# Layer norms from accumulated sums, no clipping, and own instruction lists for the first and last half batch

## The chip, the cores and the metric

The kernel runs on one core of a Trainium2 chip. The core has five engines, each with its own queue of instructions: TensorE (PE; its weight loads are PEld), VectorE (DVE), ScalarE (ACT), GpSimd (POOL) and SyncE (SP, here for loads and stores). The metric is the device time of one execution in microseconds.

## The reference

Four batches of 512 tokens of width 512 go through four residual blocks; a layer norm without gain or bias stands in front of each.

```
x = x + smoothquant_ffn(layernorm(x), gate_up = fside, down = ctx)
    # int8-like: x/s and w*s scaled per row by max/127, round, clip to +-127, matmul, rescale; silu(gate)*up between
h = layernorm(x); x = x + h + scatter_add(top-512 tokens: sigmoid(score) * (gelu(h @ w1 + b1) @ w2 + b2))
    # all 512 tokens are chosen, so it is an ordinary gated feed-forward block
x = x + ssm(ctx, z = layernorm(x))
    # u = silu(conv(in_proj(ctx))); per channel and state: s = s*exp(delta*A) + delta*u*B; y = sum(s*C) + D*u; y*silu(z)
x = x + softmax mixture of 8 low-rank maps(layernorm(x))
```

Rounding is to the nearest integer. A row is divided by its own largest magnitude over 127 first, so the rounded values lie within 127 but for the rounding of the division.

## The kernel before

Everything of one batch lies in SBUF: tokens are 4 tiles of 128 partitions by 512 (`xs`), channels of the scan likewise. The scan over 512 steps is 64 slots (16 states by 4 channel tiles). A slot is: ScalarE's `decay` (exp of delta times A, into PSUM, L620), GpSimd's product du*B into a ring of 8 buffers (L463, three slots ahead), VectorE's scan instruction (L1170), VectorE's product with C (L1164, its C row spread by TensorE into PSUM, L828, once in four slots), and GpSimd's add into y (L490). The scan of a batch is spread over the block work: slots 0 to 31 run beside the quantized block of the same batch, slots 32 to 63 beside its feed-forward block.

Order is written by hand: `ORDER` holds for each engine a list of (stage, piece) pairs, made with `pieces((stage, first, count), ...)`. `LATE` says which pieces belong to the batch before. `walk` runs the list without the late pieces for batch 0, then the whole list three times (batch b and the late pieces of b-1), then the late pieces alone for batch 3. So the first and the last half batch have the order of the full round with pieces left out; `ONCE` marks the weights' preparation, which only the first has. That preparation loads the fp32 weights, splits them into two fp16 parts on ScalarE and GpSimd (L505, L523 to L527, L1089), and stores w1's parts to memory, from which `w1a` and `w1b` bring them.

The four layer norms are q (in front of the quantized block), f (feed-forward), z (the gate of the scan's output) and x (the mixture). Each has VectorE's `bn_stats` and `bn_aggr` per token tile (L1107, L1110), GpSimd's small steps `inv_std` (minus mean, variance plus eps, power -0.5, product; L441 to L446), and ScalarE's pass that applies them (L542, for z the Silu of L533, for the kept residual L550).

In the quantized block `smooth1`/`smooth2` get the column scales, `quant1`/`quant2` on VectorE multiply by them, take the row maxima and the scales (pieces 0 to 2), ScalarE's `round1`/`round2` scale a row and add 1.5*2^23 (L675), VectorE clips (pieces 3 and 4, L1253), TensorE transposes, and ScalarE subtracts the constant again (L658). `down` rescales into `xn` (L1291) and adds that to x (L1294). `route` adds the feed-forward result (L1309), `y_add` the scan's (L1153), after `y_gate` (L1132) has multiplied y by the silu.

ScalarE keeps one table of functions at a time; a change stands in the profile as ACT_TABLE_LOAD on the line of the function that needs it.

## Time and profile before

| | |
|---|---|
| median of 3 runs | 1094.67 us (1094.27 to 1096.11) |
| the profiled execution | 1096.68 us, span 1094.9 us |
| TensorE's granted clock, mean | 0.84 of full speed |
| busy: TensorE, VectorE, ScalarE, GpSimd | 827.3, 850.7, 639.3, 769.3 us |
| table loads of ScalarE | 110 of 1.283 us |

The span runs from the first to the last instruction of one profiled execution; the rest of its time lies around it. Busy time is the sum over the span and says nothing of which engine is waited for where.

### The profile page before, as it was taken

To read this page: it belongs to the slowest core of one execution; us is meant where nothing else is said; L and a number is where in the kernel's file an instruction comes from. 1 tells how busy PE (TensorE), PEld (TensorE's weight loads), DVE (VectorE), ACT (ScalarE), POOL (GpSimd) and SP (SyncE) were. 2 spreads that over 40 slices of the span, in tenths; PEclk is the share of its full clock that TensorE was granted. 3 is DMA by queue.
4 is the path that set the end of the run, shared out by engine and by line. 5 is a ranking of instruction groups with operands and counts; after the bars stand their busy time and mean duration, and the time that the engine had idled before them with its cause. 6 is when DMAs were issued, how large, how long until landed. Compare 5 with 4: busy or idle time off the path is not lost.

```text
span 1094.9 us, 12026 instructions
## 1 busy us (share of the span) xinstructions
PE 827.3 (76%) x3916; PEld 491.0 (45%) x3916; DVE 850.7 (78%) x1061; ACT 639.3 (58%) x890; POOL 769.3 (70%) x671
## 2 busy tenths in 40 slices
PE   5501534999966985999867966999858948999397
PEld 2201323745443544645443535545434527564253
DVE  5668898788599898788599898789599898775511
ACT  2637544969755445969646447878746347876220
POOL 1057877979966577979956569979956569997300
PEclk9655656999977896999977997999977987999779
DMA  8404802512030044403030045312021044320001
GB/s 237 155 10 120 303 23 83 164 39 79 19 116 20 20 159 147 161 35 89 10 116 19 20 173 175 125 38 79 21 104 30 11 173 151 110 87 10 0 1 38
DMA packets 52521, 94.97 MB, mean 87 GB/s; under 512 B 9302, under 2 KB 20090, under 8 KB 51947
## 3 DMA queue, kind: packets, MB, share of 16 engines
q1 hardware_dynamic: 43114, 77.29, 20.6%
q10 hardware_dynamic: 9344, 16.91, 5.2%
q8 instruction: 31, 0.51, 0.2%
q14 instruction: 32, 0.25, 0.1%
HBM read 85.67 MB, written 8.52 MB: 86 GB/s over the span
## 4 chain that ended last, share of the span: by engine, by line
PE 45%; DVE 22%; ACT 16%; issue 9%; POOL 6%; SPq 1%; DMA 0%; DVEq 0%; ACTq 0%; POOLq 0%
PE main L787 16%; PE main L960 15%; DVE ring L1170 4%; PE main L735 3%; ACT L719 3%; ACT fq L719 3%; ACT dA L620 3%; PE main L803 3%; DVE ring L1164 2%; PE main L1008 2%; DVE rm L1242 2%; ACT L620 2%; PE main L988 1%; POOL ring L463 1%; POOL y L490 1%
## 5 line engine op out<-in xcount | busy, mean ns | idle before, releaser
L490 POOL TENSOR_TENSOR y<-y,ring 128x512 f32<-128x512 f32 x256 | 338.3, 1324 | 52.0 <-DVE ring L1164 51.7
L1170 DVE TENSOR_TENSOR_SCAN ring<-dA,ring 128x512 f32<-128x512 f32 x256 | 311.2, 1216 | 56.1 <-ACT dA L620 49.9
L463 POOL TENSOR_TENSOR ring<-du,Bs 128x512 f32<-128x512 f32 x256 | 331.2, 1295 | 24.6 <-DMA Bs<-b_rows 24.6
L620 ACT ACTIVATE dA<-delta,A_c 128x512 f32<-128x512 f32 x256 | 172.2, 687 | 158.0 <-DVE ring L1170 155.8
L960 PE MATMUL main<-late,fq 128*128 128x512 f32 x512 | 229.9, 603 | 0.0
L1164 DVE TENSOR_TENSOR ring<-ring,bcC 128x512 f32<-128x512 f32 x256 | 170.3, 665 | 62.2 <-PE bcC L828 62.1
L787 PE MATMUL main<-hb,w_r 128*128 128x256 f16 x1536 | 184.0, 281 | 18.1 <-ACT fq L719 12.2
L787 PEld LDWEIGHTS main<-hb,w_r 128*128 128x128 f16 x1536 | 153.6, 101 | 52.3 <-issue 28.4
L960 PEld LDWEIGHTS main<-late,fq 128*128 128x128 f32 x512 | 98.8, 194 | 115.9 <-issue 114.9
L828 PE MATMUL bcC<-bc,pick 96*128 96x512 bf16 x64 | 27.2, 425 | 55.8 <-DVE ring L1164 55.6
L620 ACT ACT_TABLE_LOAD x51 | 65.4, 1283 | 3.1 <-DVE up_by L1082 2.2
L719 ACT ACTIVATE fq<-main,vecs,down_by 128x256 f32<-128x256 f32 x128 | 63.1, 564 | 5.1 <-PE main L787 4.6
L454 POOL TENSOR_TENSOR sq<-rt,half_c 128x4 f32<-128x4 f32 (+1 forms) x8 | 6.9, 860 | 74.8 <-DVE rt L1223 45.5
L1008 PE MATMUL main<-UT,late 128*128 128x512 f32 x128 | 56.9, 592 | 0.0
L787 PE MATMUL main<-late,W_hl 128*128 128x512 f16 x192 | 51.0, 431 | 5.7 <-DVE late L1096 5.7
L719 ACT ACT_TABLE_LOAD x40 | 51.3, 1283 | 4.4 <-PE main L787 3.8
L787 PE MATMUL main<-V_hl,late 128*128 128x512 f16 x192 | 51.7, 427 | 0.0
L735 PE MATMUL main<-ident,late 128*128 128x128 f32 x136 | 26.4, 346 | 30.5 <-ACT late L542 25.1
L471 POOL TENSOR_TENSOR xn<-xn,du 128x512 f32<-128x512 f32 x16 | 20.3, 1266 | 38.7 <-ACT xn L602 38.7
L1125 DVE SCALAR_TENSOR_TENSOR delta<-main,conv_c,delta 128x511 f32<-128x511 f32 (+2 forms) x48 | 35.4, 748 | 9.2 <-ACT delta L565 8.0
L735 PEld LDWEIGHTS main<-ident,late 128*128 128x128 f32 x136 | 21.7, 181 | 37.8 <-ACT late L542 26.3
L787 PEld LDWEIGHTS main<-late,W_hl 128*128 128x128 f16 x192 | 20.5, 108 | 35.4 <-issue 11.3
(216 smaller groups left out, 1213.6 us busy)
## 6 DMA issues: line engine op xcount, KB each, us to landing
w_r<-w_parts SPq DMA_DIRECT2D x64, 512.0 KB, 4.0
late<-in_L_ffn_w_dram SPq DMA_DIRECT2D x5, 4096.0 KB, 14.4
Bs<-b_rows ACTq DMA_DIRECT2D x64, 256.0 KB, 3.4
x<-in_x_dram SPq DMA_DIRECT2D x4, 1024.0 KB, 6.3
fq<-in_fside_BxS2xS_dram SPq DMA_DIRECT2D x4, 1024.0 KB, 5.4
out_dram<-x SPq DMA_DIRECT2D x4, 1024.0 KB, 4.7
c_sb<-in_ctx_dram SPq DMA_DIRECT2D x4, 512.0 KB, 5.7
w_parts<-w_r SPq DMA_DIRECT2D x4, 512.0 KB, 4.5
```

What stands on the lines that cost most here:

```text
L463: nc.gpsimd.tensor_tensor(ring[:, i % RING, :], du[b % 2][:, e, :], Bs[:, n % 2, :], ALU.mult).then_inc(sems["dbu"], 1)
L490: nc.gpsimd.tensor_tensor(y[b % 2][:, e, :], y[b % 2][:, e, :], ring[:, i % RING, :], ALU.add).then_inc(sems["ysum"], 1)
L620: nc.scalar.activation(dA[:, i % 2, :], delta[b % 2][:, e, :], ACT.Exp, scale=A_c[:, e, n:n + 1]).then_inc(sems["exp"], 1)
L719: nc.scalar.activation(gT[:, f, :], src, ACT.Gelu_apprx_tanh, bias=b1_c[:, f:f + 1], scale=down_by[:, 0:1]).then_inc(sems[f"up{h}_a"], 1)
L735: return nc.tensor.transpose(dst, src, ident[0:src.shape[0], 0:src.shape[0]])
L787: m = nc.tensor.matmul(bank, left(a, k), right(c, k), start=(k == 0 and n == 0), stop=(k == DK - 1 and n == 2))
L803: m = nc.tensor.matmul(bank, in_T[:, k, e * P:(e + 1) * P], ctxT[:, k, :], start=(k == 0), stop=(k == CK - 1))
L960: m = nc.tensor.matmul(bank, gT[:, f, i * P:(i + 1) * P], w2_sb[:, f, :], start=False, stop=(f == FK - 1))
L1008: m = nc.tensor.matmul(bank, vxT[:, i, j * P:(j + 1) * P], UT[:, j, :], start=(j == 0), stop=(j == T - 1))
L1125: nc.vector.scalar_tensor_tensor(delta[b % 2][:, e, s:L], bank[:, 0:L - s], conv_c[:, e, TAPS - 1 - s:TAPS - s], delta[b % 2][:, e, s:L], ...
L1164: nc.vector.tensor_tensor(r, r, bcC[:], ALU.mult).then_inc(sems["cmul"], 1)
L1170: nc.vector.tensor_tensor_scan(r, dA[:, i % 2, :], r, 0.0, ALU.mult, ALU.add).then_inc(sems["scan"], 1)
```

## The change

- `ORDER_FIRST` and `ORDER_LAST` are lists of their own for the first and the last half batch; `ORDER` stays for the three full rounds, with new places for most pieces. `ONCE` is no longer used.
- The layer norms f, z and x no longer use `bn_stats`. The VectorE instruction that makes the new x also writes its row sum (`accum_out`): `down` (now four scalar_tensor_tensor adds, one per token tile), `route` and `y_add` (now scalar_tensor_tensor). ScalarE then makes minus the mean with a Copy of one column and the sum of squared differences with a Square over the tile that writes its row sum (`sq_f`, `sq_z`, `sq_x`; the tile it writes is not used). GpSimd's step has three small operations instead of four. q stays as it is.
- The clips are gone; TensorE's transposes wait for ScalarE's rounding.

The lists are cut to those of which the text speaks.

```diff
+ORDER_FIRST = {
+    "sp": pieces(("load", 0, 3), ("load_w", 0, 3), ("w1a", 0, 4), ("load_w2", 0, 1)),
+    "pool": pieces(("ln_q", 0, 1), ("soft", 0, 4), ("scan_go", 0, 3), ("scan", 0, 1), ("smooth1", 0, 1), ("weights", 0, 1),
...
+    "act": pieces(("ctx_t", 0, 1), ("in_proj", 0, 1), ("conv", 0, 1), ("x_proj", 0, 1), ("dt_proj", 0, 1), ("soft", 0, 1),
+        ("cast_go", 0, 2), ("norm_q", 0, 1), ("y_init", 0, 1), ("scan_go", 0, 1), ("scan", 0, 1), ("weights", 0, 1), ("scan", 1, 1),
+        ("round1", 0, 1), ("scan", 2, 2), ("quant1", 0, 1), ("scan", 4, 2), ("round1", 1, 1), ("scan", 6, 2), ("quant1", 1, 1),
+        ("scan", 8, 1), ("quant1", 2, 1), ("silu", 0, 1), ("scan", 9, 3), ("round2", 0, 1), ("scan", 12, 1), ("quant2", 0, 1),
+        ("scan", 13, 2), ("round2", 1, 1), ("scan", 15, 1), ("quant2", 1, 1), ("scan", 16, 1), ("quant2", 2, 1), ("scan", 17, 1),
...
+    "dve": pieces(("ln_q", 0, 1), ("in_proj", 0, 1), ("ctx_max", 0, 1), ("x_proj", 0, 1), ("weights", 0, 2), ("soft", 0, 1),
+        ("weights", 2, 2), ("cmax1", 0, 1), ("weights", 4, 1), ("scan", 0, 1), ("cmax1", 1, 1), ("smooth1", 0, 1), ("quant1", 0, 1),
+        ("scan", 1, 1), ("quant1", 1, 2), ("scan", 2, 7), ("gateup", 0, 1), ("scan", 9, 1), ("silu", 0, 1), ("cmax2", 0, 1),
+        ("weights", 5, 1), ("smooth2", 0, 1), ("scan", 10, 2), ("quant2", 0, 3), ("scan", 12, 6), ("down", 0, 1), ("scan", 18, 4),
+        ("ln_f", 1, 1), ("scan", 22, 10)),
+}
...
 ORDER = {
-    "act": pieces(("scan", 32, 3), ("gelu0", 6, 1), ("scan", 35, 3), ("gelu0", 7, 1), ("ctx_t", 0, 1), ("scan", 38, 4), ("keep", 0, 1),
-        ("scan", 42, 4), ("in_proj", 0, 1), ("conv", 0, 1), ("scan", 46, 1), ("gelu1", 0, 1), ("scan", 47, 3), ("gelu1", 1, 1),
-        ("scan", 50, 1), ("x_proj", 0, 1), ("scan", 51, 2), ("gelu1", 2, 3), ("scan", 53, 2), ("dt_proj", 0, 1), ("scan", 55, 1),
-        ("soft", 0, 1), ("gelu1", 5, 1), ("scan", 56, 1), ("gelu1", 6, 2), ("cast_go", 0, 1), ("scan", 57, 3), ("norm_q", 0, 1),
-        ("scan", 60, 1), ("gate_z", 0, 1), ("scan", 61, 2), ("gate_z", 1, 1), ("y_init", 0, 1), ("scan_go", 0, 1), ("weights", 0, 1),
-        ("scan", 0, 1), ("norm_x", 0, 1), ("xt_x", 0, 1), ("cast_go", 1, 1), ("scan", 1, 2), ("round1", 0, 1), ("scan", 3, 3),
-        ("relu", 0, 2), ("round1", 1, 1), ("quant1", 0, 1), ("scan", 6, 3), ("quant1", 1, 1), ("relu", 2, 1), ("quant1", 2, 1),
-        ("scan", 9, 1), ("relu", 3, 1), ("scan", 10, 1), ("silu", 0, 1), ("scan", 11, 1), ("mix", 0, 1), ("vt", 0, 2), ("scan", 12, 2),
-        ("vt", 2, 1), ("scan", 14, 1), ("vt", 3, 1), ("round2", 0, 1), ("scan", 15, 1), ("round2", 1, 1), ("scan", 16, 1),
-        ("quant2", 0, 1), ("scan", 17, 1), ("quant2", 1, 2), ("scan", 18, 3), ("norm_f", 0, 1), ("scan", 21, 1), ("ln_f", 0, 1),
-        ("scan", 22, 4), ("gelu0", 0, 1), ("scan", 26, 2), ("ln_f", 1, 1), ("scan", 28, 1), ("gelu0", 1, 2), ("scan", 29, 3),
-        ("gelu0", 3, 3)),
...
+    "act": pieces(("scan", 32, 4), ("ctx_t", 0, 1), ("gelu0", 6, 2), ("scan", 36, 5), ("keep", 0, 1), ("scan", 41, 4),
+        ("in_proj", 0, 1), ("scan", 45, 1), ("conv", 0, 1), ("scan", 46, 2), ("gelu1", 0, 2), ("scan", 48, 4), ("x_proj", 0, 1),
+        ("scan", 52, 1), ("gelu1", 2, 3), ("scan", 53, 1), ("dt_proj", 0, 1), ("scan", 54, 2), ("soft", 0, 1), ("gelu1", 5, 2),
+        ("sq_z", 0, 1), ("gelu1", 7, 1), ("sq_z", 1, 1), ("scan", 56, 3), ("cast_go", 0, 1), ("scan", 59, 1), ("norm_q", 0, 1),
+        ("scan", 60, 2), ("sq_z", 2, 1), ("scan", 62, 1), ("scan_go", 0, 1), ("sq_z", 3, 1), ("gate_z", 0, 2), ("scan", 0, 1),
+        ("y_init", 0, 1), ("sq_x", 0, 2), ("scan", 1, 1), ("sq_x", 2, 2), ("cast_go", 1, 1), ("norm_x", 0, 1), ("xt_x", 0, 1),
+        ("round1", 0, 1), ("scan", 2, 2), ("relu", 0, 1), ("scan", 4, 1), ("round1", 1, 1), ("scan", 5, 1), ("relu", 1, 1),
+        ("scan", 6, 2), ("quant1", 0, 1), ("scan", 8, 1), ("quant1", 1, 2), ("relu", 2, 2), ("scan", 9, 1), ("silu", 0, 1),
+        ("scan", 10, 1), ("mix", 0, 1), ("scan", 11, 2), ("vt", 0, 1), ("scan", 13, 1), ("vt", 1, 2), ("scan", 14, 2), ("vt", 3, 1),
+        ("round2", 0, 1), ("scan", 16, 1), ("round2", 1, 1), ("scan", 17, 1), ("quant2", 0, 1), ("scan", 18, 1), ("quant2", 1, 1),
+        ("scan", 19, 1), ("quant2", 2, 1), ("sq_f", 0, 4), ("scan", 20, 3), ("norm_f", 0, 1), ("scan", 23, 1), ("ln_f", 0, 1),
+        ("scan", 24, 3), ("gelu0", 0, 1), ("scan", 27, 1), ("gelu0", 1, 3), ("ln_f", 1, 1), ("scan", 28, 3), ("gelu0", 4, 1),
+        ("scan", 31, 1), ("gelu0", 5, 1)),
...
+    "dve": pieces(("scan", 32, 3), ("ln_q", 0, 1), ("scan", 35, 7), ("route0", 0, 1), ("scan", 42, 3), ("in_proj", 0, 1),
+        ("scan", 45, 3), ("route0", 1, 1), ("scan", 48, 5), ("ctx_max", 0, 1), ("x_proj", 0, 1), ("scan", 53, 4), ("soft", 0, 1),
+        ("scan", 57, 2), ("route1", 0, 1), ("scan", 59, 2), ("cmax1", 0, 1), ("scan", 61, 3), ("scan_end", 0, 1), ("route1", 1, 1),
+        ("cmax1", 1, 1), ("y_gate", 0, 2), ("smooth1", 0, 1), ("y_add", 0, 1), ("scan", 0, 1), ("quant1", 0, 3), ("xt_x", 0, 1),
+        ("scan", 1, 9), ("gateup", 0, 1), ("scan", 10, 1), ("silu", 0, 1), ("mix", 0, 1), ("mixed", 0, 1), ("cmax2", 0, 1),
+        ("mixed", 1, 1), ("scan", 11, 1), ("mixed", 2, 1), ("scan", 12, 1), ("smooth2", 0, 1), ("mixed", 3, 1), ("scan", 13, 2),
+        ("add", 0, 1), ("quant2", 0, 1), ("add", 1, 1), ("quant2", 1, 2), ("scan", 15, 6), ("down", 0, 1), ("add", 2, 1),
+        ("scan", 21, 2), ("add", 3, 1), ("scan", 23, 1), ("ln_f", 1, 1), ("scan", 24, 8)),
 }
...
+ORDER_LAST = {
...
+    "pool": pieces(("scan", 32, 21), ("gate_z", 0, 1), ("scan", 53, 11), ("gate_z", 1, 1), ("scan_end", 0, 1), ("ln_x", 0, 1)),
+    "act": pieces(("gelu0", 6, 1), ("scan", 32, 2), ("gelu0", 7, 1), ("scan", 34, 5), ("keep", 0, 1), ("scan", 39, 3), ("gelu1", 0, 1),
+        ("scan", 42, 4), ("gelu1", 1, 2), ("scan", 46, 3), ("gelu1", 3, 3), ("scan", 49, 3), ("sq_z", 0, 1), ("scan", 52, 2),
+        ("sq_z", 1, 1), ("gelu1", 6, 1), ("scan", 54, 1), ("gelu1", 7, 1), ("scan", 55, 6), ("sq_z", 2, 1), ("scan", 61, 1),
+        ("gate_z", 0, 1), ("scan", 62, 1), ("sq_z", 3, 1), ("gate_z", 1, 1), ("sq_x", 0, 4), ("norm_x", 0, 1), ("xt_x", 0, 1),
+        ("relu", 0, 4), ("mix", 0, 1), ("vt", 0, 4)),
...
-            for s, k in ORDER[name]:
-                if not is_late(name, s, k):
-                    stages[s](0, FIRST, k)
+            for s, k in ORDER_FIRST[name]:
+                stages[s](0, FIRST, k)
             for b in range(1, B):
                 for s, k in ORDER[name]:
-                    if s in ONCE:
-                        continue
                     stages[s](b - 1 if is_late(name, s, k) else b, LOOP, k)
-            for s, k in ORDER[name]:
-                if is_late(name, s, k):
-                    stages[s](B - 1, LAST, k)
+            for s, k in ORDER_LAST[name]:
+                stages[s](B - 1, LAST, k)
 
         tokens = "(i p) d -> p i d"
         block = stack.enter_context(nc.Block())
...
+            def inv_std_of_squares(n, stage, halves=False):
+                def go(b, when, h):
+
+                    tiles = slice(h * T // 2, (h + 1) * T // 2) if halves else slice(0, T)
+                    width = T // 2 if halves else T
+                    g = stage + "_g"
+                    after(pool, stage + "_s", b, (h + 1) * T if halves else 2 * T)
+                    nc.gpsimd.tensor_scalar(ve[n][:, tiles], spread_sq[n][:, tiles], 1.0 / DM, LN_EPS, ALU.mult, ALU.add).then_inc(sems[g], 1)
+                    after(pool, g, b, 3 * h + 1)
+                    nc.gpsimd.tensor_tensor(rs[n][:, tiles], ve[n][:, tiles], half_c[:, T:T + width], ALU.pow).then_inc(sems[g], 1)
+                    after(pool, g, b, 3 * h + 2)
+                    nc.gpsimd.tensor_tensor(nmr[n][:, tiles], nm[n][:, tiles], rs[n][:, tiles], ALU.mult).then_inc(sems[g], 1)
+                    if n == "f":
+                        nc.gpsimd.tensor_tensor(rs_keep[:], rs[n][:], ones[:, 0:T], ALU.add).then_inc(sems[g], 1)
+                return go
...
+            def sq_z(b, when, i):
+                h, j = divmod(i, T // 2)
+                after(act, "up1_p", b, FK // 2)
+                after(act, f"dn{h}_v", b, j + 1)
+                nc.scalar.activation(nm["z"][:, i:i + 1], total["z"][:, i:i + 1], ACT.Copy, scale=-1.0 / DM).then_inc(sems["gate_z_s"], 1)
+                after(act, "gate_z_s", b, 2 * i + 1)
+                nc.scalar.activation(hb[:, i, :], xs[b % 2][:, i, :], ACT.Square, bias=nm["z"][:, i:i + 1],
+                                     accum_out=spread_sq["z"][:, i:i + 1]).then_inc(sems["gate_z_s"], 1)
...
+            def squares(stage, n, dst, ready, per=1):
+                def go(b, when, i):
+                    after(act, ready, b, per * (i + 1))
+                    nc.scalar.activation(nm[n][:, i:i + 1], total[n][:, i:i + 1], ACT.Copy, scale=-1.0 / DM).then_inc(sems[stage + "_s"], 1)
+                    after(act, stage + "_s", b, 2 * i + 1)
+                    nc.scalar.activation(dst[:, i, :], xs[b % 2][:, i, :], ACT.Square, bias=nm[n][:, i:i + 1],
+                                         accum_out=spread_sq[n][:, i:i + 1]).then_inc(sems[stage + "_s"], 1)
+                return go
...
-                after(pe, "quant1_v", b, QUANT_SCALE + piece + 1)
+                after(pe, "quant1_r", b, T * (piece + 1))
...
-            def gate_z(b, when, h):
-                lo, hi = h * T // 2, (h + 1) * T // 2
-                after(dve, f"dn{h}_v", b, T // 2)
-                stats("gate_z", "z", xs[b % 2], b, lo, hi, h * GATE_STATS)
...
-                    nc.vector.tensor_tensor(xs[b % 2][:, i, :], xs[b % 2][:, i, :], main[:, SLOT["y_add", i], :], ALU.add).then_inc(sems["y_add_v"], 1)
+                    nc.vector.scalar_tensor_tensor(xs[b % 2][:, i, :], main[:, SLOT["y_add", i], :], 1.0, xs[b % 2][:, i, :], ALU.mult, ALU.add,
+                                                   accum_out=total["x"][:, i:i + 1]).then_inc(sems["y_add_v"], 1)
...
-                def clipped(b, a, side):
-                    after(dve, stage + "_r", b, T * (a + 1))
-                    nc.vector.tensor_scalar(side, side, MAGIC - QMAX, MAGIC + QMAX, ALU.max, ALU.min).then_inc(sems[stage + "_v"], 1)
...
-                after(dve, "down_m", b, T)
-                nc.vector.tensor_tensor(xs[b % 2][:], xs[b % 2][:], xn[:], ALU.add).then_inc(sems["down_v"], 1)
+                for i in range(T):
+                    after(dve, "down_m", b, i + 1)
+                    nc.vector.scalar_tensor_tensor(xs[b % 2][:, i, :], xn[:, i, :], 1.0, xs[b % 2][:, i, :], ALU.mult, ALU.add,
+                                                   accum_out=total["f"][:, i:i + 1]).then_inc(sems["down_v"], 1)
...
-                if piece == 0:
-                    after(dve, "down_v", b, 1)
-                    stats("ln_f", "f", xs[b % 2], b)
-                else:
-                    low_part("ln_f", h_hl)(b)
...
-                                                   ALU.mult, ALU.add).then_inc(sems[f"dn{h}_v"], 1)
+                                                   ALU.mult, ALU.add, accum_out=total["z"][:, i:i + 1]).then_inc(sems[f"dn{h}_v"], 1)
...
-            def ln_x(b, when, piece):
-                after(dve, "y_add_v", b, T)
-                stats("ln_x", "x", xs[b % 2], b)
```

## Rows read from the trace of the kernel before

**Rows 1.** The profile page, its part 1: busy us, share of the span, instructions.

```profile
PE 827.3 (76%) x3916; PEld 491.0 (45%) x3916; DVE 850.7 (78%) x1061; ACT 639.3 (58%) x890; POOL 769.3 (70%) x671
```

**Rows 2.** Windows by stage: stretch, us, PE, PEld, DVE, ACT, POOL busy, PEclk, DMA, GB/s.

```profile
0.00:183.86 183.86, 67.94 (x237) 39.94 (x237) 141.17 (x167) 87.43 (x111) 100.12 (x90) 0.64 0.42 135
669.73:804.81 135.08, 122.86 (x618) 72.42 (x618) 106.35 (x127) 101.83 (x135) 122.68 (x106) 0.95 0.29 97
804.81:912.05 107.24, 77.73 (x348) 46.23 (x349) 98.12 (x131) 52.01 (x86) 65.64 (x58) 0.79 0.18 65
912.05:1094.90 182.85, 155.67 (x782) 93.76 (x782) 96.09 (x127) 90.47 (x123) 104.20 (x93) 0.90 0.16 53
```

**Rows 3.** Chain of waits, quantized stage of the third round: start, us, what.

```profile
812.99 2.48 DVE st_x L1107 x4
...
884.39 1.76 DVE c_sb L1253
...
895.32 2.30 DVE x L1294
...
897.65 2.48 DVE st_f L1107 x4
```

**Rows 4.** Groups by line on VectorE: busy us, mean ns of one, idle before.

```profile
L1170 DVE TENSOR_TENSOR_SCAN ring<-dA,ring 128x512 f32<-128x512 f32 x256 | 311.2, 1216 | 56.1 <-ACT dA L620 49.9 <-POOL ring L463 6.0
...
L1164 DVE TENSOR_TENSOR ring<-ring,bcC 128x512 f32<-128x512 f32 x256 | 170.3, 665 | 62.2 <-PE bcC L828 62.1
...
L1309 DVE SCALAR_TENSOR_TENSOR x<-main,sig,x 128x512 f32<-128x512 f32 x16 | 11.9, 747 | 4.0 <-PE main L960 4.0
...
L1153 DVE TENSOR_TENSOR x<-x,main 128x512 f32<-128x512 f32 x16 | 10.4, 679 | 1.7 <-PE main L735 1.7
...
L1107 DVE BATCH_NORM_STATS2 st_z<-x 128x6 f32<-128x512 f32 x16 | 10.2, 680 | 0.0
...
L1110 DVE BATCH_NORM_AGGREGATE mv_z<-st_z 128x2 f32<-128x6 f32 x16 | 2.0, 166 | 0.3
```

**Rows 5.** Windows of the clip line alone: stretch, us, VectorE busy (instructions), clock, DMA.

```profile
804.81:912.05 107.24, 6.81 (x4) 0.79 0.18 65
```

**Rows 6.** Timeline of GpSimd beside a clip: start, us, what, idle before.

```profile
842.01 2.25 POOL L490 TENSOR_TENSOR y<-y,ring 128x512 f32<-128x512 f32 x1
```

**Rows 7.** Groups by line on ScalarE.

```profile
L620 ACT ACTIVATE dA<-delta,A_c 128x512 f32<-128x512 f32 x256 | 172.2, 687 | 158.0 <-DVE ring L1170 155.8 <-ACT xn L578 1.2
...
L620 ACT ACT_TABLE_LOAD x51 | 65.4, 1283 | 3.1 <-DVE up_by L1082 2.2
...
L542 ACT ACTIVATE xn<-x,nmr_f,rs_f 128x512 f32<-128x512 f32 x16 | 11.7, 806 | 1.0 <-POOL nmr_f L446 1.0
...
L705 ACT ACTIVATE sig<-th 128x4 f32<-128x4 f32 x4 | 0.8, 207 | 0.1
```

**Rows 8.** Timelines of GpSimd and ScalarE, feed-forward stage, third round.

```profile
768.66 1.26 POOL L471 TENSOR_TENSOR xn<-xn,du 128x512 f32<-128x512 f32 x1 [0.95 <-ACT xn L602]
...
783.08 1.27 POOL L475 TENSOR_TENSOR du<-delta,y 128x512 f32<-128x512 f32 x1
...
803.09 1.52 ACT L533 ACTIVATE hb<-x,nmr_z,rs_z 128x512 f32<-128x512 f32 x2 [7.06 <-POOL nmr_z L446]
```

**Rows 9.** Timelines of GpSimd and VectorE, first half batch.

```profile
109.39 1.27 POOL L463 TENSOR_TENSOR ring<-du,Bs 128x512 f32<-128x512 f32 x1
...
127.78 1.52 DVE L1270 SCALAR_TENSOR_TENSOR hb<-main,sc,wsc_bc 128x512 f32<-128x512 f32 x2 [0.20 <-PE main L871]
...
164.21 2.85 DVE L1291 SCALAR_TENSOR_TENSOR xn<-main,sc,wsc_bc 128x512 f32<-128x512 f32 x4
```

**Rows 10.** Timelines of ScalarE and VectorE, tail of the last half batch.

```profile
1023.97 1.52 ACT L533 ACTIVATE hb<-x,nmr_z,rs_z 128x512 f32<-128x512 f32 x2 [9.74 <-POOL nmr_z L446]
...
1031.23 2.47 DVE L1107 BATCH_NORM_STATS2 st_x<-x 128x6 f32<-128x512 f32 x4
...
1036.20 2.93 ACT L542 ACTIVATE late<-x,nmr_x,rs_x 128x512 f32<-128x512 f32 x4 [10.71 <-POOL nmr_x L446]
```

103 lines of the change are left out of this document (55 added, 48 removed).

## Prediction

> **What bounds the kernel now.** I read the page's first part, then busy time by stage, the chain of waits, the groups by line, and the timelines of each engine where one stage hands over to the next. Over the whole span VectorE is the busiest engine, 850.7 of 1094.9 us, with TensorE 23 us and GpSimd 81 us behind it [rows 1]; no engine is full, so the stages have to be seen apart. I cut the span at two points that repeat every 242.3 us: TensorE's first up-projection matmul (183.86, and 669.73 and 912.05 in the two last of the three full rounds) and VectorE's first y gate (804.81 in the third round). This gives four stretches [rows 2]: the first half batch (183.86 us), the feed-forward stage (135.08), the quantized stage (107.24) and the last half batch (182.85). In the feed-forward stage TensorE and GpSimd are each busy for 123 of 135 us and VectorE for 106: the scan's two GpSimd products per slot and the fp32 down projection set it. In the quantized stage VectorE is busy for 98.1 of 107.2 us and the others are not. What the change takes from VectorE lies mostly there.
>
> The chain of that stage [rows 3] goes through the change's own pieces: the four statistics of the layer norm x, those of f, the add in front of them, and one of the four clips. So it has on the path 2.48 us of statistics twice, with their aggregates behind them (four of 0.16 or less each), and 1.76 us; the other clips are hidden behind TensorE's hidden-layer matmuls.
>
> **VectorE, per batch.** Removed: twelve statistics and twelve aggregates, 12 x (0.68 + 0.16) = 10.1 us, a third of it the gate's [rows 4]; four clips, 6.81 us [rows 5]. Added: y_add as scalar_tensor_tensor costs what the route one costs, 0.747 for 0.679, so 4 x 0.07 = 0.3 us; the single 2.29 us add of `down` becomes 4 x 0.75 = 3.0 us, +0.7. The write of a row sum has no row. Below it can be free, inside the pass; above I take a small instruction of its own, as mv_z's 0.166 us [rows 4]: 12 x 0.166 = 2.0 us. A gain from it is excluded, as nothing else is taken out of that pass. I take the upper end, because a sum per partition has to be written somewhere after the last element. VectorE: -16.9 + 1.0 + 2.0 = -13.9 us a batch, -56 in all.
>
> The Trainium skill (VectorE: DVE Perf Modes, "Two Vector instructions with no wait between them") says that an operation which also writes its accumulator is two instructions, the second an accumulator read. That speaks against the change: by it all twelve pay; by a free sum VectorE would lose 15.9 us a batch instead of 13.9, which over the eight on the path is 1.3 us a batch, 5 us in all. No row of this case decides it.
>
> **ScalarE, per batch.** Added: twelve Copies of one column, as sig, 0.207 us, and twelve Squares over 128x512 with one pointer operand, for which the nearest row is the Identity with two, 0.806 [rows 7]; I add nothing to 0.17 for the sum and take 0.17. One piece is about 1.2 us, twelve 14 us. Removed: in the lists I count the places where the table changes between exp, gelu, silu and ln: a full round has 27 before and 21 after, 91 for 109 over the kernel. Eighteen loads less at 1.283 us are 23 us [rows 7]. ScalarE: +57 - 23 = +34 us. It is idle for 55 of the 107 us of the quantized stage [rows 2], so the squares cost where they stand on the chain only.
>
> **GpSimd.** One small product less per statistics step. While a clip ran, the GpSimd product beside it took 2.25 us for about 1.3 [rows 6]; four clips are about 2.9 us a batch. This cover is free time in the quantized stage (GpSimd 66 of 107), so I count nothing.
>
> **Quantized stage, followed through the new lists.** After y_gate: the statistics of x leave VectorE (-2.9 us), but y_add grows by 0.3 to 1.0, one scan (1.2) and the scales (0.5) come in front of the x transposes, and ScalarE's fourth square waits behind a decay for that scan; its squares end 2 us behind y_add, GpSimd needs 1.6, norm_x starts about 1.3 us later than now. Hidden layer: 0.7 us earlier. Then quant1 no longer waits for a clip between rounding and transposes, and the first V product is no longer inside it: gate/up 3 us earlier. But that product (2.6 us) now stands behind mix, and smooth2's spread behind the second output matmul: quant2's scales come at 882 for 878.9. The clips of quant2 (1.50 + 1.76) and their queue places go, and six scans instead of five stand in front of `down`, which starts at 893 for 892.4. Behind it: multiplications 2.9, adds 3.1, the last square 2.2 behind, GpSimd 1.6, and norm_f waits for one decay: 10.5 us, about as now. So the stage ends about 1 us later, with 24 scan slots done for 23; a slot is 2.46 us of GpSimd in the next stage. Net -1 us. Bounds: nothing gained and 2 us lost, or all of VectorE's relief here, 5.7 + 6.8 - 1.9 (the extra slot) - 2 = 8.6 us.
>
> **Feed-forward stage.** The softplus on GpSimd (12 products, 15.6 us) starts at 768.66, when ScalarE's Ln ends, and everything behind it is GpSimd's queue: four scan products with their adds, four more adds, two gate steps [rows 8]. In front of it are VectorE's subtraction and ScalarE's Exp and Copy, and in front of Exp a decay that waits for the scan. The scan is one slot ahead (1.22 + 0.66 us of VectorE), the list has one decay more there (0.69): 1.2 us earlier [rows 4, 7]. Behind the softplus GpSimd now has 4 x 2.46 + 4 x 1.23 + 2 x 1.25 = 17.3 us until its last add, for 20.5 us to y_gate now: the gate's statistics (1.5 us) and the last silu pair behind them [rows 8] end ahead of the add or just with it, -3.2. All four silus come behind the last square, so I give 0.6 back: -3.8, rounded to -4. Bounds: 0, if the four silus in a row take what the statistics give; -12.2, where TensorE would be full [rows 2].
>
> **First half batch.** Slot 0's scan now runs ahead of the second column maximum, the 4.9 us of weight rests move behind cmax2, GpSimd's weight products (16 us) start at once behind smooth1 instead of behind three scan products: the scan resumes at 105 for 109.4 [rows 9]. Quant1 goes from rounding to TensorE without the clip: gate/up at 120 for 127.8; the weight rests eat 4.9 of it; no clip in quant2; `down` at 160.6 for 164.2. So -3.5, but one slot fewer is done at the end: -2.5. Bounds: +1 to -9 (gate/up's lead plus the statistics).
>
> **Last half batch.** TensorE waits for only 2.9 us between 912 and the end of its down projection; I take 1 us of it, as the C casts stand behind long matmuls. The tail is serial: the way from the last route over the gate's statistics and GpSimd's four small steps to the silu at 1023.97 becomes a square (1.2) and three steps (1.3), but GpSimd's last scan add (1.3) now stands behind them and both y gates behind it: -1.4; x's statistics and steps (1031.23 to 1036.2) become the lag of the last square, 2 us, and 1.6, -1.1 [rows 10]. Together -3.5. Bounds: +1 to -7.
>
> **The sum.** -2.5 - 3 x 4 - 3 x 1 - 3.5 = -21 us. The profiled execution took 1096.68 us for a span of 1094.9, so it would come to 1075.7; it lies 2.0 us above the median of the runs shown, 1094.67, from which I count: 1073.7, so 1074. The kernel's runs spread by 0.17%; 0.2% (2.2 us) is about what tells it from no change.
>
> **Rivals.** First, VectorE's relief counts in full: the quantized stage, 91% VectorE, shrinks by 8.6 instead of 1, three times, and the first half batch by 5 instead of 2.5: 1074 - 25 = 1049. For it: the share; against it: between mix and quant2 TensorE's row of V, transposes and output products is as long as VectorE's, and there VectorE would wait.
>
> Second, only the half batches gain: in the feed-forward stage TensorE and GpSimd are both at 91%, and an earlier softplus is paid back in C casts that wait. Then -2.5 - 3.5, and little from the quantized stages: 1088.
>
> Third, slower: Square is not in the table that is loaded. ScalarE then loads around every group of squares. Four groups a batch are on the chain (the last z, two of x, f), 16 in all; my 21 us are gone at 1.3 us a group, that is at one load each, and at two (2.57 us) the time is 1074 + 41 = 1115. Against it: Identity and Relu run between Exp and Gelu with no load on their lines; Exp has loads on its own [rows 7].
>
> The Trainium skill (ScalarE: Activation LUTs, "Table sets: the hidden batching unit") says that cheap functions stand in every set as filler and names relu, copy, identity and abs; where Square is among them, this rival falls. The trace agrees for Identity, and shows no Square.
>
> **How the numbers follow.** The forecast 0.52 (its own range 1062 to 1084: the quantized stage at -4 or +1, the feed-forward at -6 or -2), relief in full 0.20, only the half batches 0.14, no difference 0.04, slower 0.10. Faster by over 0.2% is 0.86, same 0.04, slower 0.10. From 1046 to 1094 lie the forecast, nearly all of the two faster rivals and half of no difference; the slower one is left out.
>
> **What would show it.** VectorE's busy time near 795 us, ScalarE's near 673 with 91 or so table loads, no rows of statistics but q's, no row of the clip line. From one first up-projection to the next 237 us, of which y_gate comes after 131 and the quantized stage keeps 106; the softplus' start 1 us earlier. Squares near 0.8 us; table loads on their line would show the third rival, a quantized stage under 102 us the first, a feed-forward stage of 135 the second. Wrong it would be if C casts on TensorE wait for long behind scans that ScalarE's squares hold up.

## The result and the profile after

The changed kernel took 1084.76 us in the median of 4 runs (1084.47 to 1085.05), the kernel before beside it 1095.21 (4 runs): the ratio is 0.9905, with an interval of 0.9888 to 0.9922. Run again on another chip it took 1085.66 (1084.46 to 1086.52), ratio 0.9915 [0.99, 0.993]. The kernel is about 1% faster. The time lies inside the range, but the gain is 10 us where 21 were forecast.

The profiled execution took 1084.62 us. First the page's first part, which answers to [rows 1].

```profile
PE 826.3 (76%) x3908; PEld 492.7 (46%) x3916; DVE 794.3 (73%) x1009; ACT 659.7 (61%) x1016; POOL 749.5 (69%) x655
```

VectorE has lost 56.4 us and ScalarE gained 20.4; the span lost 12.1. The windows by stage, with the columns of [rows 2], this time for all eight stretches (first half; feed-forward and quantized stage three times; last half):

```profile
0.00:182.65 182.65, 67.62 (x235) 40.90 (x237) 130.27 (x160) 89.98 (x122) 92.41 (x85) 0.65 0.42 135
182.65:316.14 133.49, 123.38 (x619) 72.70 (x619) 104.63 (x125) 97.34 (x141) 125.13 (x107) 0.96 0.27 91
316.14:421.06 104.92, 74.48 (x345) 45.34 (x348) 89.69 (x124) 60.77 (x112) 63.66 (x57) 0.79 0.20 71
421.06:555.93 134.87, 125.43 (x619) 73.60 (x619) 100.61 (x122) 96.50 (x138) 120.39 (x103) 0.93 0.29 98
555.93:662.11 106.18, 75.42 (x345) 45.12 (x348) 89.73 (x124) 60.71 (x112) 63.71 (x57) 0.81 0.20 70
662.11:797.50 135.39, 125.24 (x619) 73.61 (x619) 101.59 (x122) 96.02 (x138) 118.37 (x103) 0.94 0.28 98
797.50:904.24 106.74, 77.65 (x345) 46.99 (x348) 89.87 (x124) 61.00 (x112) 63.70 (x57) 0.77 0.19 67
904.24:1082.80 178.56, 157.10 (x782) 94.45 (x782) 87.94 (x117) 97.43 (x145) 102.13 (x90) 0.89 0.16 54
```

Of the stretches of before that are not shown ahead, the two other feed-forward stages took 134.03 and 134.98 us and the two other quantized ones 109.69 and 107.17. So the terms of the sum stand like this:

| us | forecast | measured |
|---|---|---|
| first half batch | -2.5 | -1.21 |
| three feed-forward stages | -4 each | -0.54, -0.11, +0.31 |
| three quantized stages | -1 each | -4.77, -0.99, -0.50 |
| last half batch | -3.5 | -4.29 |
| span | -21 | -12.1 |

Next the groups by line on VectorE and ScalarE that answer to [rows 4, 7] (busy us, mean ns of one, idle before).

```profile
L1236 DVE TENSOR_TENSOR_SCAN ring<-dA,ring 128x512 f32<-128x512 f32 x256 | 311.2, 1216 | 113.7 <-ACT dA L690 107.9 <-POOL ring L515 5.3
...
L1230 DVE TENSOR_TENSOR ring<-ring,bcC 128x512 f32<-128x512 f32 x256 | 169.3, 662 | 28.4 <-PE bcC L898 28.4
...
L690 ACT ACTIVATE dA<-delta,A_c 128x512 f32<-128x512 f32 x256 | 172.6, 685 | 137.4 <-DVE ring L1236 136.8
...
L690 ACT ACT_TABLE_LOAD x42 | 53.9, 1283 | 2.9 <-DVE up_by L1152 2.2
...
L602 ACT ACTIVATE late<-x,nm_x 128x512 f32<-128x512 f32 x16 | 11.6, 722 | 0.5
...
L1218 DVE SCALAR_TENSOR_TENSOR x<-main,x 128x512 f32<-128x512 f32 x16 | 10.4, 683 | 1.7 <-PE main L805 1.7
...
L602 ACT ACTIVATION_READ_ACCUMULATOR late<-x,nm_x 128x1 f32 x16 | 3.0, 187 | 0.0
...
L1218 DVE DVE_READ_ACCUMULATOR x<-main,x 128x1 f32 x16 | 1.3, 83 | 0.0
```

The scan instruction takes as long as before, but VectorE is idle in front of it for 113.7 us instead of 56.1, 107.9 of them waiting for ScalarE's decays instead of 49.9. In front of the products with C it is idle for 28.4 us instead of 62.2. Over the span its idle time grew by 44.3 us, from 244.2 to 288.5: most of VectorE's 56.4 us of relief has become idle time. That does not make ScalarE the one limit: in front of its decays it waits 136.8 us for the scan. The Squares have no table load on their lines (L602, and L587 for the gate's), and the loads over the kernel fell from 110 to 92.

The chain of waits of the third quantized stage, as [rows 3] (start, us, what):

```profile
806.93 0.08 DVE x L1218
807.01 1.15 DVE ring L1236
808.16 0.02 issue
808.18 0.69 ACT dA L690
808.87 0.13 ACT nm_x L600
809.01 0.02 issue
809.03 0.81 ACT late L602 x2
...
820.75 9.67 PE main L857 x36
...
889.11 0.81 ACT xn L602 x2
```

Both groups of statistics are gone from it, and the squares have their places; the way from the last add over a scan and a decay to the fourth square is the lag that was forecast. The longest piece of it is TensorE's.

### The profile page after: what moved, and what is told of

It reads as the page before. It is cut to its first block, busy times and chain, and to the rows that moved or that the text cites. A ratio compares the mean times of both kernels' runs of the same rounds, so it can differ in the third digit from the quotient of the medians.

```text
span 1082.8 us, 12092 instructions
## 1 busy us (share of the span) xinstructions
PE 826.3 (76%) x3908; PEld 492.7 (46%) x3916; DVE 794.3 (73%) x1009; ACT 659.7 (61%) x1016; POOL 749.5 (69%) x655
## 4 chain that ended last, share of the span: by engine, by line
PE 33%; POOL 25%; issue 15%; ACT 14%; DVE 11%; SPq 1%; DMA 0%; POOLq 0%; ACTq 0%; DVEq 0%
PE main L857 12%; POOL y L542 9%; POOL ring L515 8%; PE main L1030 6%; PE main L805 4%; PE main L1078 3%; DVE ring L1236 2%; POOL delta L525 2%; POOL xn L523 2%; ACT dA L690 2%; POOL du L527 1%; PE main L1058 1%; ACT L690 1%; DVE ring L1230 1%; ACT fq L789 1%
## 5 line engine op out<-in xcount | busy, mean ns | idle before, releaser
L1236 DVE TENSOR_TENSOR_SCAN ring<-dA,ring 128x512 f32<-128x512 f32 x256 | 311.2, 1216 | 113.7 <-ACT dA L690 107.9
L542 POOL TENSOR_TENSOR y<-y,ring 128x512 f32<-128x512 f32 x256 | 330.9, 1294 | 69.2 <-DVE ring L1230 69.0
L515 POOL TENSOR_TENSOR ring<-du,Bs 128x512 f32<-128x512 f32 x256 | 327.4, 1281 | 2.4 <-DMA Bs<-b_rows 2.4
L690 ACT ACTIVATE dA<-delta,A_c 128x512 f32<-128x512 f32 x256 | 172.6, 685 | 137.4 <-DVE ring L1236 136.8
L1030 PE MATMUL main<-late,fq 128*128 128x512 f32 x512 | 226.8, 596 | 0.2 <-ACT fq L789 0.2
L857 PE MATMUL main<-hb,w_r 128*128 128x256 f16 x1536 | 190.2, 289 | 11.5 <-ACT fq L789 5.6
L1230 DVE TENSOR_TENSOR ring<-ring,bcC 128x512 f32<-128x512 f32 x256 | 169.3, 662 | 28.4 <-PE bcC L898 28.4
L857 PEld LDWEIGHTS main<-hb,w_r 128*128 128x128 f16 x1536 | 157.9, 103 | 49.7 <-issue 22.7
L805 PE MATMUL main<-ident,xn 128*128 128x128 f32 x128 | 26.1, 372 | 50.1 <-ACT xn L612 31.6
L857 PE MATMUL main<-V_hl,late 128*128 128x512 f16 x192 | 49.3, 415 | 0.0
L805 PEld LDWEIGHTS main<-ident,xn 128*128 128x128 f32 x128 | 20.7, 191 | 55.9 <-ACT xn L612 33.5
```

The source lines that it names most:

```text
L515: nc.gpsimd.tensor_tensor(ring[:, i % RING, :], du[b % 2][:, e, :], Bs[:, n % 2, :], ALU.mult).then_inc(sems["dbu"], 1)
L542: nc.gpsimd.tensor_tensor(y[b % 2][:, e, :], y[b % 2][:, e, :], ring[:, i % RING, :], ALU.add).then_inc(sems["ysum"], 1)
L690: nc.scalar.activation(dA[:, i % 2, :], delta[b % 2][:, e, :], ACT.Exp, scale=A_c[:, e, n:n + 1]).then_inc(sems["exp"], 1)
L805: return nc.tensor.transpose(dst, src, ident[0:src.shape[0], 0:src.shape[0]])
L857: m = nc.tensor.matmul(bank, left(a, k), right(c, k), start=(k == 0 and n == 0), stop=(k == DK - 1 and n == 2))
L1030: m = nc.tensor.matmul(bank, gT[:, f, i * P:(i + 1) * P], w2_sb[:, f, :], start=False, stop=(f == FK - 1))
```

## Experiments

Each row of this table is one profiled execution, cut at the same marks as the windows; the first column of times is the median of the timed runs. "Softplus" is the start of GpSimd's softplus in the three feed-forward stages, counted from the stage's first up-projection matmul. The executions of one kernel differ, by up to 14 us in h, and a row shows one of them: that of z took 1079.53 us where its five others took 1086.9 to 1088.4, and those of a, h and m are among their kernel's shortest. In the code below, a line of a list ends where the cut ends, and the comments with a run's letter are not in the kernels.

| kernel | median, ratio to before | first half | feed-forward | quantized | last half | softplus |
|---|---|---|---|---|---|---|
| before | | 183.9 | 134.0 135.0 135.1 | 109.7 107.2 107.2 | 182.9 | 99.6 98.8 98.9 |
| after | 1084.8, 0.9905 | 182.7 | 133.5 134.9 135.4 | 104.9 106.2 106.7 | 178.6 | 100.2 101.6 102.1 |
| a old lists | 1082.1, 0.9893 | 181.3 | 133.6 133.0 133.5 | 104.1 107.4 104.1 | 181.3 | 100.5 99.9 100.5 |
| b clips back | 1105.5, 1.009 | 191.0 | 135.1 135.1 135.4 | 108.2 109.9 110.3 | 178.5 | 101.6 101.8 102.1 |
| c q's statistics later | 1098.3, 1.0023 | 182.3 | 139.3 139.2 139.4 | 104.8 106.3 106.3 | 178.5 | 105.9 106.0 106.2 |
| f only no clips | 1082.6, 0.9874 | 179.3 | 135.0 134.1 135.0 | 105.7 106.6 105.7 | 178.3 | 98.9 99.7 98.8 |
| g q's statistics earlier | 1080.1, 0.9861 | 183.8 | 133.6 136.2 135.7 | 105.0 104.7 104.7 | 174.3 | 100.3 103.0 102.5 |
| h old lists, new last | 1086.8, 0.9914 | 183.9 | 132.5 133.5 132.9 | 107.7 103.3 107.4 | 178.5 | 99.5 98.8 99.8 |
| z gate by statistics | 1087.3, 0.9911 | 181.9 | 135.6 135.6 136.5 | 104.9 102.9 102.9 | 177.3 | 101.6 101.6 102.5 |
| d before, shifted | 1098.6, 1.003 | 187.1 | 134.0 134.6 134.6 | 109.7 107.7 107.7 | 182.9 | 99.5 100.1 100.1 |
| j a third of up1 less | 1074.4, 0.9797 | 183.6 | 132.6 134.6 134.5 | 104.5 104.5 104.5 | 174.8 | 99.3 101.3 101.2 |
| k no gelu | 1069.6, 0.9753 | 181.9 | 134.3 131.3 131.2 | 106.3 104.5 104.5 | 174.9 | 101.0 98.0 97.9 |

The times of b, c, f, n and t lie clearly outside every range that was expected of them.

### Which part brings the time

**Only the clips (f), the old lists with the other two parts (a), the clips put back (b).** In f the kernel before loses its four clips:

```diff
-                after(pe, "quant1_v", b, QUANT_SCALE + piece + 1)
+                after(pe, "quant1_r", b, T * (piece + 1))
...
-                        clipped(b, piece - 3, (left, right)[piece - 3])
```

> The kernel before with its clips left out and nothing else changed: TensorE's transposes wait for ScalarE's rounding, bn_stats and the lists stay. The output differs from a clipped one only by rounding beyond 127, as in the changed kernel. Theory 1 (the clips are the larger part of the gain, VectorE's chain in the quantized stage): 1.5 us for each quantized stage and 2 us in the first half batch, 1087 to 1091. Theory 2 (the other VectorE work sets the stage, and a clip on it is covered): 1093 to 1096.

f took 1082.55 us, 0.9874 [0.9856, 0.9893]: as much off as the whole change, or a little more. a is before's own lists (pieces of the clips and statistics taken out, `sq_f`, `sq_z`, `sq_x` put in their places):

```diff
-        ("soft", 0, 1), ("gelu1", 5, 1), ("scan", 56, 1), ("gelu1", 6, 2), ("cast_go", 0, 1), ("scan", 57, 3), ("norm_q", 0, 1),
-        ("scan", 60, 1), ("gate_z", 0, 1), ("scan", 61, 2), ("gate_z", 1, 1), ("y_init", 0, 1), ("scan_go", 0, 1), ("weights", 0, 1),
+        ("soft", 0, 1), ("gelu1", 5, 1), ("scan", 56, 1), ("gelu1", 6, 2), ("sq_z", 0, 2), ("cast_go", 0, 1), ("scan", 57, 3), ("norm_q", 0, 1),
+        ("scan", 60, 1), ("gate_z", 0, 1), ("scan", 61, 2), ("sq_z", 2, 2), ("gate_z", 1, 1), ("y_init", 0, 1), ("scan_go", 0, 1),
```

> The changed kernel's operations (accumulated sums, squares, no clips) in the order of the kernel before: its list, cut into first, full and last as it was, with the statistics and clips taken out and the squares put in front of the norms that need them. Theory 1 (the operations bring the gain, through the quantized stages and the two half batches, and the new lists bring little because TensorE's queue sets the feed-forward stage under either): 1084 to 1090 us, the feed-forward stage at 134 to 135. Theory 2 (the gain is the lists', the operations only move work from VectorE to ScalarE): 1093 to 1097. Theory 3 (the old feed-forward order is the better one, and the new one gives its gain away): under 1082, the feed-forward stage at 131 to 132.

It took 1082.06 (1080.02 to 1091.04), 0.9893 [0.986, 0.9926], with the 110 table loads of before. b puts the four clips into the new lists:

```diff
-        ("scan", 1, 9), ("gateup", 0, 1), ("scan", 10, 1), ("silu", 0, 1), ("mix", 0, 1),
+        ("scan", 1, 4), ("quant1", 3, 1), ("scan", 5, 2), ("quant1", 4, 1), ("scan", 7, 3), ("gateup", 0, 1),
```

> The changed kernel with the four clips per batch put back between rounding and transposes, among the scan slots as they stood before. Theory 1 (a clip stands on the way from rounding to TensorE's transposes, so it costs there although VectorE is idle for 17 us of each quantized stage): 2 us for each full round and 3 us in the first half batch, 1092 to 1095. Theory 2 (VectorE has room, and TensorE's row of V products and hidden-layer products hides them): 1084 to 1087.

It took 1105.52, 1.009 [1.0073, 1.0106]: slower than before the change. The clips are worth 20.8 us in the new lists, 8.4 of them in the first half, 3.3 to 3.7 in each quantized stage and 1.6 in the first feed-forward stage; the other feed-forward stages and the last half are as they were. The clips themselves are 27 us of VectorE (four times the 6.81 of [rows 5]). So the removal of the clips carries the change in these runs; the norms add 0.5 us to it in the old lists (f to a), and the new lists take 2.7 back (a to after), both less than a's own spread.

**A delay (d)** of 2.3 us of VectorE ahead of the first clip of the kernel before, to see whether what follows keeps its times:

```diff
+                        if when == FIRST and stage == "quant1" and piece == 3:
+                            nc.vector.tensor_reduce(junk[:], ones[:].unsqueeze(1).broadcast_to([P, 16, P]), AX_X, ALU.max)
```

> The kernel before with 2.3 us of VectorE work added ahead of the first clip of the first half batch, and nothing else. It measures what a shift in time alone does to stages whose instructions are the same. Theory 1 (the stages behind it repeat to 0.3 us, so differences between kernels are those of their instructions): 1097 us, the last half at 182.9 us. Theory 2 (TensorE's granted clock falls behind idle stretches and comes back at times that depend on when they fall, so equal stages differ): quantized stages and the last half off by 2 to 5 us each, up or down, and the time anywhere from 1088 to 1102.

The first half grew by 3.3 us, every stage behind it kept its time within about 0.5. The median is 1.003 [1.0014, 1.0046] of before. In this execution, then, stages of unchanged instructions with unchanged neighbours repeat to half a microsecond. That is one execution: the eleven of d go from 1095.56 to 1103.37, and inside the feed-forward stage the softplus of d starts 1.3 and 1.2 us later than that of before in the second and third round, while the stage ends no later.

**The new list for the last half alone (h)**, the old ones elsewhere:

```diff
 ORDER_LAST = {
-    "pool": pieces(("scan", 32, 26), ("gate_z", 0, 1), ("scan", 58, 6), ("scan_end", 0, 1), ("gate_z", 1, 1), ("ln_x", 0, 1)),
+    "pool": pieces(("scan", 32, 21), ("gate_z", 0, 1), ("scan", 53, 11), ("gate_z", 1, 1), ("scan_end", 0, 1), ("ln_x", 0, 1)),
...
```

> The new operations in the old order for the first half batch and the full rounds, and the changed kernel's own list for the last half batch. With the old order throughout, the last half took 181.27 us, in the changed kernel 178.56. Theory 1 (the own list is worth that difference wherever it stands): 1079 to 1080 us, the last half at 178 to 179. Theory 2 (the difference is the granted clock of TensorE behind its idle stretch in the tail, which moves with when that stretch comes): the last half anywhere from 175 to 182, and the time with it.

1086.79 (1080.29 to 1094.02 in 12 runs), 0.9914 [0.9887, 0.9941], no better than a or after. Its times go with the granted clock: runs of 1080.3 to 1081.5 us had a mean granted clock of 0.848 to 0.851, those of 1086.3 to 1087.4 had 0.841 to 0.842, those of 1091.0 to 1094.0 had 0.829 to 0.834. Which of the two makes the other is not shown, and the clock does not tell everything: z took 1079.53 us at 0.850 and 1086.9 to 1088.4 at 0.851 to 0.853. The parts' differences of 0.5 and 2.7 us above are smaller than that.

### Why the feed-forward stage gained nothing

The forecast had the softplus start 1.2 us earlier; it starts 3.2 us later in the third round. In front of it stands `dt_proj` on TensorE. TensorE's timeline of before, third feed-forward stage (start, us, what, idle before; the stage starts at 669.73):

```profile
752.37 1.98 PE L817 MATMUL main<-xn,dt_T 16*128 16x512 f32 x4
754.97 2.28 PE L817 MATMUL main<-xn,dt_T 16*128 16x512 f32 x4 [0.63 <-ACT du L590]
```

and of after (the stage starts at 662.11):

```profile
662.11 5.28 PE L857 MATMUL main<-hb,w_r 128*128 128x256 f16 x24 [1.46 <-issue]
...
699.73 0.39 PE L898 MATMUL bcC<-bc,pick 96*128 96x512 bf16 x1 [2.48 <-DVE ring L1230]
...
746.38 1.98 PE L887 MATMUL main<-xn,dt_T 16*128 16x512 f32 x4
748.91 3.55 PE L887 MATMUL main<-xn,dt_T 16*128 16x512 f32 x4 [0.55 <-ACT du L660]
```

`dt_proj` begins 82.64 us into the stage before and 84.27 after. The windows up to there, first of before, then of after:

```profile
669.73:752.37 82.64, 80.82 (x491) 52.31 (x491) 68.30 (x86) 65.48 (x91) 75.24 (x62) 0.98 0.35 113
```

```profile
662.11:746.38 84.27, 81.79 (x490) 52.80 (x490) 67.21 (x90) 62.30 (x88) 73.83 (x64) 0.97 0.34 113
```

TensorE has the same matmuls to do ahead of `dt_proj` in both (490, and one more record before) and is busy for 80.8 of 82.6 us before. It had 1.8 us to give; after, it waits 2.5 for a C row, whose buffer comes free with VectorE's product (L1230) behind q's statistics. Behind `dt_proj`'s start the second group of it takes 3.55 us for 2.28, at a granted clock of 0.54 for 1.00, and the list's second decay stands in front of Exp: from `dt_proj` to Exp 8.50 us for 6.69, from Exp to the softplus 9.34 for 9.60. Together 1.63 + 1.81 - 0.26 = 3.2 us. Of the 1.81, most is not the change's: in d, whose instructions there are those of before, the second group takes 3.44 to 3.78 us in all three rounds. Against d the softplus comes 0.6, 1.4 and 2.0 us later.

The page's chain puts the wait between `dt_proj` and ScalarE's first piece of it on a scan product of GpSimd. But that piece starts 1.21 us behind `dt_proj`'s first matmul here, in j and in k alike, so it is TensorE that it waits for.

The end of the stage was not where the forecast had it either. The chain of waits of before goes over TensorE's last down projection, VectorE's statistics of the gate and its column maximum into the y gate; the second line is from VectorE's timeline:

```profile
791.52 6.88 PE main L960 x16
...
801.26 3.63 DVE L1196 TENSOR_REDUCE wsc_bc<-fq 128x512 f32<-128x2048 f32 x1
...
804.81 1.22 DVE y L1132
```

GpSimd's last add of that batch is done at 801.22, 3.6 us earlier. After the change the windows (first line) show GpSimd busy for 32.0 of the 33.1 us from the softplus to its last add. The chain (second) goes through that add, and VectorE's column maximum (third) ends 0.15 us behind it; in j, and in two rounds each of g and k, the y gate waits 0.3 us for the add:

```profile
764.22:797.36 33.14, 26.35 (x80) 12.96 (x80) 21.22 (x21) 20.02 (x35) 32.02 (x30) 0.94 0.27 103
...
796.14 1.23 POOL y L542
...
793.82 3.69 DVE L1262 TENSOR_REDUCE wsc_bc<-fq 128x512 f32<-128x2048 f32 x1 [0.33 <-PE main L805]
```

**q's statistics moved (c, g).** c does them seven scan slots into the stage instead of three, g one:

```diff
-    "dve": pieces(("scan", 32, 3), ("ln_q", 0, 1), ("scan", 35, 7), ("route0", 0, 1),
+    "dve": pieces(("scan", 32, 7), ("ln_q", 0, 1), ("scan", 39, 3), ("route0", 0, 1),   # c
+    "dve": pieces(("scan", 32, 1), ("ln_q", 0, 1), ("scan", 33, 9), ("route0", 0, 1),   # g
```

> The changed kernel with one edit in the full round's list: VectorE's statistics of q (2.8 us) go from behind scan slot 34 to behind slot 38, where they were before. In the trace of the changed kernel they run ahead of the product that frees the C row, and TensorE waits 2.48 us for it in the feed-forward stage. Theory 1 (TensorE's queue sets that stage, through dt_proj and the softplus and through the last down projection): the wait goes, the softplus starts 2 to 2.5 us earlier, the stage ends 1.5 to 2.5 us earlier, 1077 to 1081. Theory 2 (another wait ends last: GpSimd or the scan): 1083 to 1086.

> The changed kernel with VectorE's statistics of q (2.8 us) placed behind scan slot 32, where VectorE is idle for 2.54 us in the trace of the changed kernel, and no longer in the four slots ahead of the C row for which TensorE waits 2.48 us. Theory 1 (TensorE's queue sets the feed-forward stage, through dt_proj and the softplus): the wait goes without coming back, the softplus starts 2 to 2.5 us earlier, the stage takes 132 to 133 us for 135, and the time is 1076 to 1080 us. Theory 2 (the wait shows up at a later C row, as when the statistics went to slot 38): 1084 to 1088. Theory 3 (GpSimd's products set the stage wherever the softplus starts): 1084.

c took 1098.34, 1.0023 [1.0009, 1.0036], g 1080.09, 0.9861 [0.9845, 0.9876]. TensorE's waits of c and then of g (their stages start at 671.86 and 663.24):

```profile
719.48 0.61 PE L898 MATMUL bcC<-bc,pick 96*128 96x512 bf16 x1 [5.35 <-DVE ring L1230]
...
761.61 1.98 PE L887 MATMUL main<-xn,dt_T 16*128 16x512 f32 x4
```

```profile
708.27 0.39 PE L898 MATMUL bcC<-bc,pick 96*128 96x512 bf16 x1 [2.69 <-DVE ring L1230]
...
749.44 1.98 PE L887 MATMUL main<-xn,dt_T 16*128 16x512 f32 x4
```

In both the wait of 2.48 us is gone from its row and stands at a later one, as 5.35 and 2.69 us. c's `dt_proj` is 5.5 us later than after's: 2.9 of more waiting, and 2.6 of more busy time for the same 490 matmuls (84.40 us at a clock of 0.93). So moving those four instructions moves the wait, and in c lengthens it; no place that was tried removes it. g's gain lies in other stages: its last half took 174.3 us for 178.6 with the same instructions.

**TensorE relieved (j), ScalarE relieved (k), the gate's norm by statistics again (z).**

```diff
-                    for n, (a, c) in enumerate(((0, 0), (0, 1), (1, 0))):
+                    for n, (a, c) in enumerate(((0, 0), (0, 1), (1, 0))[:parts]):          # j: 2 parts for up1
...
-                        nc.scalar.activation(gT[:, f, :], src, ACT.Gelu_apprx_tanh, bias=b1_c[:, f:f + 1],
+                        nc.scalar.activation(gT[:, f, :], src, ACT.Identity, bias=b1_c[:, f:f + 1],   # k
...
+                stats("gate_z", "z", xs[b % 2], b, lo, hi, h * GATE_STATS)                  # z, in place of sq_z
```

> The changed kernel with a third of the second up-projection left out (the product of the weights' low half with the high half of x; the output is less exact by it): 64 matmuls of 0.11 us, 7 us of TensorE less in each feed-forward stage and in the last half batch. It asks what sets the feed-forward stage. Theory 1 (TensorE's row, with GpSimd's right beside it): 3 to 6 us less in each of the three stages and in the last half, 1062 to 1074 us. Theory 2 (the scan, which waits for ScalarE's decays): under 1 us each, 1081 to 1085.

> The changed kernel with Identity in the place of gelu in the feed-forward block (the gelu is left out of the computation), so that ScalarE changes its table 30 to 60 times less, 15 to 20 us of ScalarE less in each feed-forward stage. The other question of the same stage. Theory 1 (TensorE's row sets it): 0 to 2 us less in each stage, 1078 to 1085. Theory 2 (ScalarE's table changes hold up the decays, VectorE's scan waits for these, and TensorE's C rows and GpSimd's adds for the scan): 4 to 8 us less each, 1060 to 1072.

> The changed kernel with the gate's layer norm z made as in the kernel before, by bn_stats on VectorE and four steps on GpSimd, without its four squares, copies and row sums. Theory 1 (VectorE is idle for 13 us in that stretch and ScalarE is not on the path either, so it doesn't matter who does it): 1083 to 1087 us. Theory 2 (the squares hold up ScalarE's decays and gelus): 1078 to 1082. Theory 3 (the statistics behind the last route stand on the path, as the forecast had it, 3 us for each stage): 1092 to 1096.

j takes 64 matmuls out of each feed-forward stage, 47 of them ahead of `dt_proj`; TensorE's busy time in the third falls from 125.2 to 120.5 us, and the stages lose 0.9, 0.3 and 0.9 us. Its TensorE, from 659.68:

```profile
697.23 0.39 PE L898 MATMUL bcC<-bc,pick 96*128 96x512 bf16 x1 [2.48 <-DVE ring L1230]
...
739.66 0.73 PE L857 MATMUL main<-hb,w_r 128*128 128x256 f16 x3 [2.91 <-ACT fq L789]
...
743.38 1.98 PE L887 MATMUL main<-xn,dt_T 16*128 16x512 f32 x4
```

Ahead of `dt_proj` TensorE is busy for 78.3 us instead of 81.8, but of the 3.5 saved 2.91 turn into a wait for a gelu, and `dt_proj` starts 0.6 us earlier. k leaves the gelu out and puts a plain copy with the bias in its place; its table loads in front of decays (L690 again):

```profile
L690 ACT ACT_TABLE_LOAD x11 | 14.1, 1283 | 2.4 <-DVE up_by L1152 2.2
```

are 11 for 42, ScalarE's busy time in the stage falls from 96 to 77 us, TensorE's wait for the C row is gone, `dt_proj` starts at 81.6 and the softplus at 98.0. The second and third stage lose 3.6 and 4.2 us, the first grows by 0.8. z changes nothing there that can be told from its spread (135.6, 135.6, 136.5; runs from 1079.53 to 1088.39 us). So up to the softplus the stage is held by a ring: TensorE's rows wait for the scan, the scan for decays, the decays for the scan and for tables that change between them, the gelus for TensorE. Taking work from VectorE leaves the stage as long as it was. Of the reliefs tried only k's shortens it by more than a microsecond, in two stages of three; and the 6 loads of a stage that the new lists save (20 for the 26 of a, in the third) did not shorten it, as a takes 133.5 us there and after 135.4. No run takes work from GpSimd, which is busy for 118 to 125 us of the stage and almost without a gap from the softplus on: whether that would shorten it is not shown.

### What the granted clock has to do with it

f's last half is 4.6 us shorter than before's, though not one instruction of it is on the clip's way. Its TensorE, behind the mixture's C casts (the stretch starts at 901.34):

```profile
1034.03 10.53 PE L785 MATMUL main<-late,W_hl 128*128 128x512 f16 x48 [1.47 <-DVE late L1094]
1044.40 2.75 PE L785 MATMUL main<-V_hl,late 128*128 128x512 f16 x12
```

and the same products in before (from 912.05):

```profile
1044.27 12.42 PE L787 MATMUL main<-late,W_hl 128*128 128x512 f16 x48 [1.42 <-DVE late L1096]
1056.53 2.75 PE L787 MATMUL main<-V_hl,late 128*128 128x512 f16 x12
```

They start 132.2 us into the stretch in before and 132.7 in f. These 60 take 15.0 us in before, at a granted clock of 0.87, and 13.1 in f, at 1.00; all that follows them takes 35.6 us at 0.87 and 32.4 at 0.95. So I filled TensorE's idle time at the places where it waits with products into a bank that the following one overwrites:

```diff
+            def warm(stage, bank, when):
+                for _ in range(FILL[stage][when]):
+                    nc.tensor.matmul(bank, W1_hl[:, 0, 0, 0:P], V_hl[:, 0, 0, :], start=True, stop=True)
...
+                    if i == 0:
+                        warm("y_add", bank, when)
                         after(pe, "y_gate_v", b, 2)
```

m does so in the tail of the last half alone, n also in the full rounds (ahead of `cmax1`, `xt_x` and `ln_f`).

> The changed kernel with TensorE kept busy in the two idle stretches of the tail of the last half batch: 36 matmuls of 128x512 in fp16 (0.216 us each at the high level) into the free bank ahead of the transposes of y, 30 ahead of those of the normed x; their results are overwritten. Nothing else changes. Theory 1 (the granted clock falls in idle stretches, and the rows behind them pay: 3.7 us for 16 transposes, 9.7 to 12.4 us for 48 hidden-layer products): the last half goes from 178.6 to 171 to 174 us, the time to 1077 to 1081. Theory 2 (more activity lowers the granted clock later, or the filling delays what it waits for): 178 to 181, 1084 to 1088.

> As the kernel with the filled tail, and in the full rounds too: 14 matmuls ahead of the second column maximum's transposes, 20 ahead of those of the normed x, 36 ahead of those of the normed f. Theory 1 (idle stretches cost the clock): quantized stages at 102 to 104 us for 105 to 107, feed-forward stages 2 us shorter for their first products, 1060 to 1072 us. Theory 2 (the granted clock has a budget, and what is filled is paid later): 1080 to 1090.

m's last half took 172.50 us for 178.56. Its TensorE there, from 906.80:

```profile
1012.13 7.93 PE L864 MATMUL main<-V_hl,W_hl 128*128 128x512 f16 x36
...
1033.97 6.22 PE L857 MATMUL main<-late,W_hl 128*128 128x512 f16 x28 [1.42 <-DVE late L1177]
```

The products behind the filled wait run at full clock (6.22 us for 28, after 7.92) though the core does more work. That is the profiled execution, the shortest of m's six. The median, 1084.25 (1081.12 to 1086.62), 0.9885 [0.986, 0.991], cannot be told from after's: the first half and the first feed-forward stage came 1.1 and 1.5 us longer in m's profile. n took 1077.08 (1076.36 to 1084.48), 0.9835 [0.9804, 0.9866]; up0's first 24 matmuls take 2.78 us in its third round for 5.28, and the wait for the C row is 2.48 us there as well and starts 2.5 us earlier in the stage.

Such filling, with other numbers of products in each list, was then given to before (r), to before without clips (q), to the old lists with the norms (p), to h (t) and to g (u), to see the parts at a clock that is more alike, 0.88 to 0.90 over the span (n on one chip, r, q, p and s on a second, t and u on a third, with medians of before from 1094.73 to 1096.4):

> The kernel before with TensorE kept busy in its idle stretches, as in the changed kernel with filling: 22 matmuls ahead of the second column maximum's transposes, 18 and 30 ahead of the normed x (full rounds, last half), 36 ahead of the transposes of y in the last half, 34 behind the down products. Theory 1 (the clock falls in idle stretches whatever the kernel): the last half at 175 to 178 us for 182.9, quantized stages 1 to 2 us shorter, 1084 to 1089. Theory 2 (VectorE sets the quantized stages, so a faster TensorE gives nothing there): the last half alone, 1088 to 1091.

> The kernel before without its clips, with the same filling. Theory 1 (without the clips the same order is faster by its chain from rounding to transposes, at any clock): 8 to 12 us under the filled kernel before, 1073 to 1080. Theory 2 (the gain of leaving out the clips was the granted clock of that run): 1081 to 1088.

> The new operations in the old order throughout, with the filling: 16 ahead of the second column maximum's transposes, 22 and 30 ahead of the normed x, 36 ahead of y in the last half, 22 behind the down products and 24 ahead of the normed f. Against the filled kernel without clips it shows what the accumulated norms bring, against the filled changed kernel (1077.08) what the new lists bring. Theory 1 (norms and new lists bring nothing that can be told from the clock): 1073 to 1080. Theory 2 (the norms gain 1.4 us in each stage at a steady clock): 1064 to 1071. Theory 3 (the new lists are needed for the squares): 1082 to 1088.

> The new operations in the old order for the first half batch and the full rounds, the changed kernel's own list for the last half, and the filling. Theory 1 (the parts add up once the clock is held: the last half at 172.5 to 175.6 us as in the filled changed kernel for 176.8 with the old list): 1070 to 1075 us. Theory 2 (the last half's own list gives nothing at a held clock): 1075 to 1079.

> The filled changed kernel with VectorE's statistics of q behind scan slot 32. Unfilled, that edit took 5 us off the time, but none of it in the feed-forward stage, where the wait for a C row came back one row later; it came off the quantized stages and the last half, whose instructions are the same. Theory 1 (it was the granted clock alone): 1075 to 1079 us, as the filled changed kernel (1077.08). Theory 2 (the edit is worth something by itself): 1069 to 1074.

> The changed kernel once more, unaltered, beside the three filled ones. Theory 1 (its time is one level, 1084 to 1085): the same again. Theory 2 (it has levels of the granted clock as the kernel of old lists with the new last list has): 1078 to 1092, with the mean clock going along.

| filled | us | ratio to before | clock of the runs | us unfilled |
|---|---|---|---|---|
| r: before | 1092.14 | 0.9969 [0.9956, 0.9981] | 0.879 to 0.883 | 1094.73 |
| q: no clips | 1083.69 | 0.9895 [0.9881, 0.9908] | 0.877 to 0.884 | 1082.55 |
| p: and the norms, old lists | 1076.30 | 0.9818 [0.9796, 0.9839] | 0.888 to 0.896 | 1082.06 |
| n: and the new lists | 1077.08 | 0.9835 [0.9804, 0.9866] | 0.882 to 0.897 | 1084.76 |
| t: p with the new last list | 1082.51 | 0.9863 [0.9835, 0.989] | 0.879 to 0.893 | 1086.79 |
| u: n with q's statistics earlier | 1079.56 | 0.9858 [0.9836, 0.9879] | 0.887 to 0.892 | 1080.09 |

s is the repeat of after given above. With the waits filled the clips are worth 8.4 us, the norms 7.4 and the lists -0.8, 15.1 together; without, 13.1, 0.5 and -2.7. The clips' 13.1 hold the 4.6 of the last half in which no instruction changed. The norms' 7.4 are not shown to be theirs: p is filled at one place more than q, its clock is higher, and n's one run at 0.882 took 1084.48 us, as long as q's at 0.882 (1084.69). Nor is filling worth the same everywhere: n gains 7.7 us by it, q none. p and n are the shortest; t and u, built from the better-looking pieces, did not go below them.

## Why the prediction was right or wrong

**The feed-forward stage is the step that failed**: "in front of Exp a decay that waits for the scan. The scan is one slot ahead ...: 1.2 us earlier", and behind the softplus "everything behind it is GpSimd's queue", 2.6 us shorter; together -4 a stage, -12 in all, where -0.34 was measured. In the first half of the step I followed the chain back from the softplus over Exp and the scan and left out TensorE's queue ahead of `dt_proj`, which was busy for 80.8 of 82.6 us. The softplus came 0.6, 2.7 and 3.2 us later than in before (0.6, 1.4 and 2.0 later than in d). The second half had the wrong engine at the end of the old stage: there the y gate followed VectorE's column maximum, behind TensorE's last down projection, and GpSimd's last add was done 3.6 us before it. So the softplus of d could start 1.2 us later and its y gate came no later. After the change GpSimd's queue and VectorE's column maximum end together, 33.3 us behind the softplus in all three rounds (34.5, 36.2 and 36.2 in before, 34.5 in all three of d). The distance shrank by 1.1 to 2.9 us for 2.6, but by another path, so that the number fits is luck; what was gained there was lost in front.

It is closest to the second rival, whose feed-forward stages were to give nothing and whose half batches were to give 6.0 us (5.5 measured), though the C row waits ahead of the softplus, not behind it as the rival had it, and the quantized stages gave 6.3 us where it had little. The range that the forecast gave itself, 1062 to 1084, does not follow from its terms either: both at their ends give 1059 to 1086.

**The quantized stage** went as followed in the third round: -0.50 for -1. norm_x starts 1.8 us later in the stage (1.3 forecast), gate/up 3.0 earlier (3), `down` 0.3 later (0.6). The first rival, VectorE's relief in full, fell: VectorE is busy for 89.9 instead of 98.1 us of a stage that stays as long, and the chain goes through TensorE. The -4.77 of the first of the three was not forecast. Most of it comes with the clips: f, which only lacks these, has 105.7 us there for 109.7, and b, with them back, 108.2. Beyond that f, a and h show the quantized stage at 103 to 108 us from one round to the next.

**The last half** was -4.29 for -3.5, by its own instructions: the last route is 0.7 us earlier in the stretch (1 forecast), from it to the norm of x 1.4 are gained up to the last add (1.4) and 1.9 behind it (1.1). The products behind that stand at the clock of before: 50.4 us from the first hidden-layer product to the end, for 50.6. ScalarE's timeline shows the three places of [rows 10] (relative to 904.24: 108.9 for 111.9, and 120.1 for 124.2):

```profile
1013.18 1.52 ACT L594 ACTIVATE hb<-x,nmr_z,rs_z 128x512 f32<-128x512 f32 x2
...
1024.34 2.93 ACT L612 ACTIVATE late<-x,nmr_x,rs_x 128x512 f32<-128x512 f32 x4 [1.70 <-POOL nmr_x L498]
```

**The first half** was -1.21 for -2.5. Of [rows 9] the scan's product came at 107.69 (forecast: the scan at 105), gate/up at 125.62 (120), `down` at 163.74 (160.6). VectorE's scale there took 2.80 us (1.99 in before) beside GpSimd's weight products:

```profile
104.96 2.80 DVE L1313 TENSOR_SCALAR sc<-rm 128x8 f32<-128x8 f32 x1
```

**The engines' totals**: VectorE's held, 794.3 us (795), and so did the loads, 92 (91). ScalarE rose by 20.4 us to 659.7, for 34 to 673. A Square took 0.722 us with 0.187 for its accumulator read (0.806 and 0.17 taken), an accumulator read on VectorE 0.08 us (0.166 taken).

The Trainium skill (VectorE: DVE Perf Modes, "Two Vector instructions with no wait between them") says that an operation which also writes its accumulator is two instructions. The trace agrees: each of them has a row DVE_READ_ACCUMULATOR of its own, of 81 to 83 ns, so all twelve sums a batch pay, about 1 us.

**The third rival fell**: the 48 Squares have no table load on their lines. The Trainium skill (ScalarE: Activation LUTs, "Table sets: the hidden batching unit") says that cheap functions, relu, copy, identity and abs, stand in every set. In this trace Square behaves like them, between Exp, Gelu and Silu.

**What stays open**: how many of the 10 us are the instructions' and how many the clock's. Stages of these kernels with the same instructions differ by up to 4.6 us, and filling changes TensorE's queue as well as its clock. By both ways of measuring the new lists bring nothing (2.7 and 0.8 us on the slow side), but neither is outside the spread of a's or n's own runs. That leaving out the clips makes the kernel faster is outside it: 13.1 us without filling (4.6 of them in the last half, where no instruction changed), 20.8 in the new lists, 8.4 filled.

## What to carry to other kernels

When a chain is followed back through a queue that runs in order, sum what stands in that queue ahead of the piece: 490 matmuls of 81 us in front of `dt_proj` left 1.8 us to gain, whatever the other engines were relieved of. Follow the end of a stage back in the same way, from the instruction that marks it: the old y gate waited for VectorE, not for the queue that was forecast. What relief is worth depends on who waits for the piece: the clips, 27 us of VectorE between rounding and transposes, were worth 13.1 us alone (f), while about as much relief from the norms (31 us less of VectorE from f to a) brought 0.5 us, and with filling 7.4 that are not shown to be theirs. Where equal stages of one kernel differ by microseconds, look at the granted clock of the matmuls behind each wait before any part of the change is given the credit, and give no part the credit from one execution.

## What the hardware showed that was not expected

**The clock behind a wait moves as much time as parts of the change.** Filling 36 and 30 products into TensorE's waits of the last half made it 6.1 us shorter in m's profiled execution; the kernel h spread over 13.7 us along its mean granted clock of 0.851 to 0.829. up0's first 24 matmuls, shortly behind a wait of 10.5 us, took 5.28 us at a granted clock of 0.51, the level of 1.2 GHz, and 2.78 at 1.00, that of 2.4, where the wait was filled.

The Trainium skill (TensorE: Matmul & The Clock Gate, "HAM oscillation — how this bites in real kernels") says that idle gaps throttle TensorE again, so that what follows starts cold. The trace agrees: the matmuls behind a filled gap ran at 1.00.

**A small VectorE instruction beside large GpSimd ones**: the 128x8 scale took 2.80 us while GpSimd multiplied tiles of 128x2048 in 4.06 us each, and 0.17 in the same kernel's second half of the block. It ended as GpSimd's product did (107.76 and 107.73), and so did the 1.99 us of before (105.43 and 105.4). VectorE's larger steps beside the same products took the 2.28 us that they take elsewhere, and no run takes the products away: the cause is not shown.
